# Fetching the experts' rows inside the next attention, and splitting the experts' first layer into halves

### What is the reference?

```python
x = x + _L0_xattn_ref(_layernorm(x), ctx, ctx, ...)           # 16 heads of 64, causal
x = x + _L0_ffn_ref(_layernorm(x), Wg, alpha, ln_w, ln_b, fc1_w, fc1_b, fc2_w, fc2_b)
x = x + _L1_xattn_ref(_layernorm(x), ctx, ctx, Wq, Wk, Wv, Wo) # banded, |i - j| <= 128
x = x + _L1_ffn_ref(_layernorm(x), ...)

# _L0_ffn_ref: 8 experts, the best two of each row count, hidden width 1024
for e in range(8):
    hdn = _layernorm(xf, ln_w[e], ln_b[e])
    a = gelu(hdn @ fc1_w[e] + fc1_b[e])
    y = a @ fc2_w[e] + fc2_b[e]
    out = out + y * comb[:, e:e + 1]
```

### Which lines change?

The experts end when their results are stored. The 32 gathers move into the second attention: eight at its start for batch 0, and for each later batch four in each of two rounds of the batch before; the mix and the statistics of that batch follow two rounds later. The weight and slot tables live on through the attention. The attention makes K of its first pair and V of the first four tiles ahead of the turned inputs and Q. The experts' first layer splits weights (ScalarE hi, VectorE lo, in four parts between the activations of the block before) and inputs (VectorE), and makes three single-pass products for each full-precision one. The small tables are fetched ahead of the two weight matrices, and the first-layer weights' buffer is reloaded once it is split.

```diff
-def attention(nc, m, tag, w_dram, wo_dram, biases, blocks_of, mask, rows=None, after_loads=None):
+def attention(nc, m, tag, w_dram, wo_dram, biases, blocks_of, mask, rows=None, after_loads=None, made=None):
...
+    returning = made is not None
...
-    CT_AT, UT_AT = (2, 3), (4, 5)
+    CT_AT, UT_AT = (2, 3), ((5, 6) if returning else (4, 5))
+    GATHER_AT, MIX_AT = (0, 1), (2, 3)
...
+        if returning:
+            jobs += [("K", 0)] + [("V", unit) for unit in range(TPB)] + [("UT", 0, 0), ("UT", 0, 1), ("Q", 0)]
+        else:
+            jobs += [("UT", 0, 0), ("UT", 0, 1), ("K", 0), ("Q", 0)]
...
+                def gather(b, ts):
+
+                    ge(pool, x_mixed, TPB * b)
+                    for t in ts:
+                        for choice in range(2):
+                            tile = TPB * b + t
+                            pool.indirect_dma_start(back[:, choice, t, :], None, made,
+                                                    bass.IndirectOffsetOnAxis(ap=m.slot[:, choice, tile:tile + 1], axis=0)) \
+                                .then_inc(gathered[t], 16)
...
+                if returning:
+                    gather(0, range(TPB))
...
+                    if returning and b + 1 < B and p in GATHER_AT:
+                        gather(b + 1, range(2 * GATHER_AT.index(p), 2 * GATHER_AT.index(p) + 2))
...
+                def mix_of(b, ts):
+
+                    for t in ts:
+                        dve.wait_ge(gathered[t], 32 * (b + 1))
+                        tile = TPB * b + t
+                        dve.scalar_tensor_tensor(m.x[:, tile, :], back[:, 0, t, :], m.weight[:, 0, tile:tile + 1], m.x[:, tile, :],
+                                                 ALU.mult, ALU.add).then_inc(x_half, 1)
+                    dve.wait_ge(x_half, TPB * b + ts[-1] + 1)
+                    for t in ts:
+                        tile = TPB * b + t
+                        dve.scalar_tensor_tensor(m.x[:, tile, :], back[:, 1, t, :], m.weight[:, 1, tile:tile + 1], m.x[:, tile, :],
+                                                 ALU.mult, ALU.add).then_inc(x_mixed, 1)
+                    dve.wait_ge(x_mixed, TPB * b + ts[-1] + 1)
+                    for t in ts:
+                        chain.inc(dve.bn_stats(m.bn[:, TPB * b + t, :], m.x[:, TPB * b + t, :]))
...
+                if returning:
+                    unit_lo_of(0)
+                    k_of(0)
+                    unit_lo_of(1)
+                    unit_lo_of(2)
+                    mix_of(0, range(TPB))
...
+                        if returning:
+                            if p in MIX_AT:
+                                g = MIX_AT.index(p)
+                                mix_of(b + 1, range(2 * g, 2 * g + 2))
...
                     if 2 <= j + 2 < E:
-
-                        sp.wait_ge(h_done, NF * (j + 1))
+                        if j >= 2:
+                            sp.wait_ge(y_ready, j - 1)
+                        g.load_small(sp, j + 2)
+                        sp.wait_ge(w1_ready, HALF * (j + 1))
                         g.load_w1(sp, j + 2)
                         sp.wait_ge(o_done, NF * (j + 1))
                         g.load_w2(sp, j + 2)
...
-                    pool.wait_ge(h_done, NF * (j - 1))
+
+                    pool.wait_ge(y_ready, j - 3)
+                    pool.indirect_dma_start(g.small[:, j % 4, :], None, g.small_dram, index) \
+                        .then_inc(g.small_fetched[j % 4], 16)
+                    pool.wait_ge(w1_ready, HALF * (j - 1))
                     pool.indirect_dma_start(g.w1[:, par, :], None, g.w1_dram, index).then_inc(g.w1_fetched[par], 16)
                     pool.wait_ge(o_done, NF * (j - 1))
                     pool.indirect_dma_start(g.w2[:, par, :], None, g.w2_dram, index).then_inc(g.w2_fetched[par], 16)
...
+                def split_w1(j, c):
+                    if c == 0:
+                        g.wait_w1(act, j)
+
+                        ge(act, h_done, NF * (j - 1))
+                    act.activation(w1_hi[:, j % 2, :, 2 * c:2 * c + 2, :], raw1[:, j % 2, :, 2 * c:2 * c + 2, :],
+                                   ACT.Copy).then_inc(w1_hi_ready, 1)
...
                     for s in range(NF):
                         gelu(j, s)
+                        if j + 1 < NBLOCK and s % 2 == 1:
+                            split_w1(j + 1, s // 2)
...
                     for k in range(KD):
-                        last = pe.matmul(h_ps[n % 4][:, 0:BLOCK], raw1[:, j % 2, k, s, :], t32[:, j % 2, k, :],
-                                         start=(k == 0), stop=(k == KD - 1))
+                        for i, (w, t) in enumerate(((w1_hi, t_hi), (w1_hi, t_lo), (w1_lo, t_hi))):
+                            last = pe.matmul(h_ps[n % 4][:, 0:BLOCK], w[:, j % 2, k, s, :], t[:, j % 2, k, :],
+                                             start=(k == 0 and i == 0), stop=(k == KD - 1 and i == 2))
```

More of the change, by code:

```diff
@@ L80, in __init__ @@
         self.consts = sb("consts", [P, 3], F32)
+        self.weight, self.slot = sb("weight", [P, 2, NT], F32), sb("slot", [P, 2, NT], U32)
 class Experts:
@@ L88, in __init__ @@
         self.u = sb("g_u", [P, NT, D], F32)
-        self.weight, self.slot = sb("g_weight", [P, 2, NT], F32), sb("g_slot", [P, 2, NT], U32)
         self.owner = sb("g_owner", [P, OVER], U32)
@@ L411, in __init__ @@
         self.bo_loaded = sem("bo_loaded")
-def attention(nc, m, tag, w_dram, wo_dram, biases, blocks_of, mask, rows=None, after_loads=None):
+class Rows:
+    def __init__(self, sem, sb, x_dram, ctx_dram, bo_dram):
+        self.x_dram, self.ctx_dram, self.bo_dram = x_dram, ctx_dram, bo_dram
+        self.c = sb("c_rows", [P, TPB, D], F32)
+        self.bo = sb("bo", [P, D], F32)
+        self.x_loaded, self.c_loaded = ([sem(f"{n}_loaded{b}") for b in range(B)] for n in ("x", "c"))
+        self.bo_loaded = sem("bo_loaded")
+def attention(nc, m, tag, w_dram, wo_dram, biases, blocks_of, mask, rows=None, after_loads=None, made=None):
     first = rows is not None
+    returning = made is not None
     N = B * NP
@@ L446, in attention @@
     which = {Q: 0, K: 1, V: 2}
-    CT_AT, UT_AT = (2, 3), (4, 5)
+    CT_AT, UT_AT = (2, 3), ((5, 6) if returning else (4, 5))
+    GATHER_AT, MIX_AT = (0, 1), (2, 3)
     def v_units(n):
-        return range(TPB) if n == 0 else range(TPB + n - 1, min(TPB + n, N))
+        if n == 0:
+            return range(0 if returning else TPB)
+        return range(TPB + n - 1, min(TPB + n, N))
     def queue():
@@ L486, in attention @@
         uT_hi, uT_lo = sb("uT_hi", [P, 2, KD, S], F32R), sb("uT_lo", [P, 2, KD, S], F32R)
-        u = sb("u", [P, 2, D], F32)
+        u = m.causal_mask[:, :].rearrange("p (i d) -> p i d", d=D) if returning else sb("u", [P, 2, D], F32)
         col = {n: sb(n, [P, TPB], F32) for n in ("veps", "r0", "t1", "t2", "t3", "rstd")}
@@ L501, in attention @@
         z_hi, z_lo = sb("z_hi", [P, S], F32R), sb("z_lo", [P, S], F32R)
+        back = sb("back", [P, 2, TPB, D], F32) if returning else None
         s_ps = [ctx.enter_context(nc.psum_tensor(f"{tag}_s{i}", [P, 2, BANK], F32)) for i in range(2)]
@@ L519, in attention @@
         o_done, x_added = sem("o_done"), sem("x_added")
+        gathered = [sem(f"gathered{t}") for t in range(TPB)] if returning else None
+        x_half, x_mixed = sem("x_half"), sem("x_mixed")
         def bank_of(*job):
@@ L671, in _ @@
                     b, p = divmod(n, NP)
-                    if p == UT_AT[0] - 2 and b + 1 < B:
+                    if p == (MIX_AT[1] + 1 if returning else UT_AT[0] - 2) and b + 1 < B:
                         root_of(b + 1)
@@ L763, in _ @@
                 unit_hi_of(1)
[L764 to L769, removed]
+                if returning:
+                    k_of(0)
+                    unit_hi_of(2)
+                    for unit in range(TPB):
+                        v_of(unit)
+                    ut_of(0, 0)
+                    ut_of(0, 1)
+                else:
+                    ut_of(0, 0)
+                    ut_of(0, 1)
+                    if biased:
+                        act.wait_ge(bias_ready, 1)
+                    k_of(0)
+                    unit_hi_of(2)
                 q_of(0)
@@ L910, in after_batch @@
                     statistics_of(b)
+                def mix_of(b, ts):
[12 more added lines that the diff above has]
+                        chain.inc(dve.bn_stats(m.bn[:, TPB * b + t, :], m.x[:, TPB * b + t, :]))
+                    if ts[-1] == TPB - 1:
+                        chain.wait()
+                        for t in range(TPB * b, TPB * b + TPB):
+                            chain.inc(dve.bn_aggr(m.mv[:, t, :], m.bn[:, t, :]))
+                        chain.wait()
+                        variance_of(b)
                 if first:
@@ L914, in _ @@
                     statistics_of(0)
-                variance_of(0)
+                if returning:
+                    unit_lo_of(0)
+                    k_of(0)
```

(94 more changed lines are left out.)

5 lines of the change are left out of this document (removed).

### What did one profiled run look like?

The page is one execution under the profiler, slowest core; times in us unless marked ns, Lnnn a source line. Parts: engine busy times, 40 slices in busy tenths (PEclk is TensorE's granted clock), DMA queues, the critical chain, the costliest instruction groups (busy, mean ns, idle before and its releaser), DMA issues. The chain is left out here.

```text
span 1589.2 us, 24988 instructions
## 1 busy us (share of the span) xinstructions
PE 1338.5 (84%) x8579; PEld 1104.6 (70%) x8579; DVE 907.3 (57%) x2631; ACT 721.3 (45%) x1900; POOL 452.4 (28%) x568
## 2 busy tenths in 40 slices
PE   5899999999966089999999912889999999996786
PEld 4677777777755078899999911667777778774554
DVE  4787887877775000101101025678778787786776
ACT  4556666566642022222222202446666566664653
POOL 2633223232221700021121152542222222222352
PEclk9999999999995589999999965899999999997798
DMA  6530000000002225554555323100000000002000
GB/s 136 143 106 1 15 1 2 1 2 1 1 20 95 103 91 184 169 188 173 187 185 177 133 84 95 40 1 1 1 1 2 2 1 2 1 1 61 1 27 27
DMA packets 60660, 97.78 MB, mean 62 GB/s; under 512 B 27037, under 2 KB 50490, under 8 KB 54554
## 3 DMA queue, kind: packets, MB, share of 16 engines
q1 hardware_dynamic: 48634, 53.62, 11.0%
q0 software_dynamic: 8112, 41.91, 7.4%
q10 hardware_dynamic: 3792, 0.67, 0.3%
HBM read 83.86 MB, written 19.45 MB: 65 GB/s over the span
## 5 line engine op out<-in xcount | busy, mean ns | idle before, releaser
L649 POOL TENSOR_TENSOR att_probs<-att_probs,att_rsum 128x384 f32<-128x384 f32 x320 | 216.7, 698 | 608.1 <-DVE att_rsum L876 607.5
L734 ACT ACTIVATE att_probs<-att_s,att_negmax 128x256 f32<-128x256 f32 (+3 forms) x512 | 264.8, 527 | 171.5 <-DVE att_negmax L871 171.4
L1409 ACT ACTIVATE ex_a<-ex_h,g_small 128x256 f32<-128x256 f32 x184 | 87.3, 474 | 324.8 <-PE ex_h L1480 324.8
L1428 DVE TENSOR_SCALAR ex_t<-ex_t,g_small 128x256 f32<-128x256 f32 x46 | 22.9, 539 | 350.1 <-DMA g_small<-small_rows,g_owner 189.1
L1480 PE MATMUL ex_h<-ex_t,g_w 128*128 128x256 f32 x736 | 209.2, 408 | 1.1 <-DVE ex_t L1428 1.1
L1071 PE MATMUL att_ring<-ident,att_probs 128*128 128x128 f32 x1280 | 176.8, 280 | 22.7 <-DVE att_pT L895 11.9
L1480 PEld LDWEIGHTS ex_h<-ex_t,g_w 128*128 128x128 f32 x736 | 190.6, 331 | 6.5 <-DVE ex_t L1428 1.5
L1493 PE MATMUL ex_y<-g_w,ex_a 128*128 128x256 f32 x736 | 188.6, 379 | 0.0
L1071 PEld LDWEIGHTS att_ring<-ident,att_probs 128*128 128x128 f32 x1280 | 137.2, 141 | 65.3 <-issue 33.1
L1088 PE MATMUL att_ring<-att_pT,att_v 128*64 128x256 f32 (+1 forms) x1536 | 154.1, 350 | 0.0
L1493 PEld LDWEIGHTS ex_y<-g_w,ex_a 128*128 128x128 f32 x736 | 143.2, 195 | 14.3
(11 more groups left out here) (292 smaller groups left out, 2692.6 us busy)
## 6 DMA issues: line engine op xcount, KB each, us to landing
g_w<-in_L_ffn_fc_w SPq DMA_DIRECT2D x16, 1024.0 KB, 5.2
ex_rows<-sent_rows SPq DMA_DIRECT2D x23, 256.0 KB, 2.9
made_rows<-ex_y SPq DMA_DIRECT2D x23, 256.0 KB, 2.1
x_sb<-in_x SPq DMA_DIRECT2D x4, 512.0 KB, 5.9
out<-x_sb SPq DMA_DIRECT2D x4, 512.0 KB, 2.9
sent_rows<-in_x SPq DMA_DIRECT2D x1, 1792.0 KB, 22.1
c_rows<-in_ctx SPq DMA_DIRECT2D x3, 512.0 KB, 5.2
g_small<-small_rows SPq DMA_DIRECT2D x8, 134.0 KB, 5.5
```

The costliest lines, as they stand in the source:

```text
L649: pool.tensor_tensor(prob_tile(j, h), prob_tile(j, h), rsum[:, j, h:h + 1].to_broadcast([P, width[j]]), ALU.mult).then_inc(pool_norm_ready, 1)
L734: act.activation(prob_tile(j, h), s_ps[i % 2][:, h, 0:width[j]], ACT.Exp, bias=negmax[:, j, h:h + 1], accum_out=sums[:, j, h:h + 1], scale ...
L1409: act.activation(a_sb[:, n % RING, :], h_ps[n % 4][:, 0:BLOCK], ACT.Gelu_apprx_tanh, bias=g.b1(j, s)).then_inc(a_ready, 1)
```

### How fast was the old version?

| | us |
|---|---|
| time, median of 3 runs (1589.21 to 1592.63) | 1592.23 |
| time of the profiled execution | 1591.12 |
| its span | 1589.2 |
| TensorE busy in 560 to 930 us (experts) | 351.49 of 370 |
| TensorE busy in 930 to 1000 us (rows back, attention starts) | 15.70 of 70 |
| TensorE busy in 1000 to 1380 us (second attention) | 356.55 of 380 |
| VectorE busy in the same three stretches | 36.83, 32.85, 301.35 |
| ScalarE busy in the same three stretches | 88.76, 11.86, 221.30 |
| last statistics of the mixed rows begin, second attention's first weight load issued | 969.36, 973.01 |
| idle time before the experts' hidden products, in all | 1.1 |

### Faster or slower?

The kernel now needs 3.1% less time.

The changed kernel takes 1541.99 us (median of 4 runs, 1539.1 to 1545.68) against 1591.28 us (1589.21 to 1592.63) for the kernel before: a ratio of 0.9693, 95% interval 0.9669 to 0.9717, 49 us less. The profiled execution took 1541.94 us, its span is 1540.2 us.

| stretch, us | before | after | difference |
|---|---|---|---|
| start of the program to the experts' first hidden product | 562.47 | 566.77 | +4.3 |
| to the start of the last run of output products | 354.33 | 315.36 | -39.0 |
| to the second attention's first scores | 73.66 | 42.59 | -31.1 |
| to the adapters' first split of weights | 463.75 | 480.98 | +17.2 |
| to the end | 134.99 | 134.50 | -0.5 |

The account below looks back on a forecast made before the run. TensorE was taken to set the experts' pace, with a hole behind them where it idles. Savings of 40 + 34 + 4 less costs of 6 and 1 made 71 us: 1521 us, between 1503 and 1550.

Parts of the forecast that it names:

- The split first layer: Experts' first layer: six single-pass products replace two full-precision ones per strip, saving 0.22 us in each of 184, about 40 us.
- The hole: Between experts and second attention's first scores, where TensorE idles: 67 us falls to about 33 us, giving about 34 us.
- the barrier: Border between the experts and the second attention, ahead of the first eight gathers: costs about 3 us.
- the rest: Behind the first batch's mix and statistics, before the first scores: root, normalisation, turning and Q take 12 us.
- V ahead of the rounds: Second attention: V, taken out of the first round, gives about 4 us more.
- The start: Ahead of the experts' first hidden product: the first split costs 1 us.
- The mix inside the attention: Second attention: other batches' mix and statistics move onto VectorE while TensorE is nearly full; charged 6 us for three batches.
- The rival: Experts: ScalarE waits for next block's weights, 6 us late in 15 blocks, costing 90 us, about 1611 us; slower 0.03.

### Why was the prediction right, and where its sizes were off?

The prediction was 1521 us, between 1503 and 1550, faster; measured were 1541.99 us. The direction and both mechanisms held: 39 us came from the experts' first layer and 31 us from the hole behind the experts. The gain was 49 and not 71 us, mainly because the second attention gave 17 us back, where 2 were forecast (6 for the mix less 4 for V). Run alone, the split first layer took the kernel from 1590.68 to 1552.82 us and the returning rows only to 1578.76 us; the ratios multiply to 0.9689, and the whole change has 0.9693, so the parts do not disturb each other.

Point by point:

- **The split first layer** was put at 40 us, from 0.22 us in each of 184 strips: six single-pass products at 0.12 us in place of a hidden product of 0.93 us, the output product as before. The trace shows just that, a strip of 1.58 instead of 1.81 us. That would be about 42 us; measured are 39 us less from the first hidden product to the last run of output products. TensorE waited 11.1 instead of 6.7 us for the rows of the first blocks, which the forecast did not count.
- **The hole** was put at 34 us less and gave 31. Four terms were forecast behind the experts: 3 us for the barrier, 12 for eight gathers, 5 for the mix and statistics, 12 for the rest (32 us; the forecast says "about 33"). The last three were right: 12.3, 4.8 and 11.5 us. What was mis-sized is the first, "the barrier costs about 3 us": from the landing of the last store to the attention's first instruction it is 7.8 us, and 6.35 of them are GpSimd's DRAIN at the end of the experts. In the kernel before, that instruction lasted 24.18 us, but beside the last gathers and the mix.
- **V ahead of the rounds** was put at 4 us. The two rounds (a round is one pair of heads) that held V before fell from 17.65 and 18.96 to 15.15 and 16.44 us, 5 us together. But with the split layer alone, where the second attention is the old one, they took 17.54 and 16.00 us, so V gave between 2 and 5 us.
- **The start** was put at 1 us more and took 4.3. The split of the first block's inputs costs 1.2 us (from the load of the first rows to the first hidden product 6.09 instead of 4.90 us). Another 1.6 us arise where GpSimd sends the rows out: beside VectorE's first split of weights two of its 32 indirect transfers took 1.74 and 1.72 us to issue instead of 0.96, and the next one starts 2.05 and 2.02 us later instead of 1.27. All four kernels with the split layer show this, the two without it do not. The remaining 1.5 us lie in the first attention, which ended at 469.88 us before and at 471.44 us after, and between 468.66 and 472.73 us in the other runs' traces: that is within what the runs differ by.
- **The mix inside the attention is the step that failed**: "where TensorE is nearly full; I charge 6 us for three batches". From the first to the last low half of Q the rounds took 421.5 us before and 439.4 us after, 17.8 us more; with the 2 to 5 us that V gave, 20 to 23 us fall to the moved mix, its statistics and the later start of the next batch's inputs. The forecast moved 15 us of work onto VectorE (5 us in each of three batches), charged 6 and named no wait behind that number; by the busy shares (TensorE 357 of 380 us, VectorE 301) most of the work seems to fit beside TensorE. But the mix was put at the end of a round, between VectorE's last copy and the next round's first maximum, and there TensorE and ScalarE wait for VectorE. TensorE's wait for VectorE's copies ahead of the output projection grew from 10.6 to 24.4 us. The waits had a second price: behind three of them, of 2.3 to 2.9 us, in batches 1 and 2, TensorE's granted clock fell from 1.00 to 0.50 (1.2 GHz) for 3.4 us each, where the kernel before kept 1.00, and the mix rounds there are about 3.4 us longer than the delay alone explains. No run tells the clock's share apart from the delay's.

That this is the cause, and that it is the place and not the amount, two runs show. With the mix of batches 1 to 3 cut to one column and its statistics left out, all gathers and waits kept, the kernel took 1525.67 us, 16 us less than the changed one: so the gathers on GpSimd, their traffic and the waits for them are not it. With the same products at full width, put singly where VectorE sat idle for 0.5 to 0.7 us waiting for TensorE or ScalarE, it took 1529.63 us, 12 us less; the two mix rounds of a batch were 13.31 and 13.98 us, as short as with one column, instead of 15.50 and 17.58 us, TensorE's wait was 12.9 us, and its clock stayed at 1.00 through batches 1 to 3. So 12 us of the kernel's time, of the 17 that the attention lost, are the price of where the products stood, the fallen clock included. The rest goes with what stayed at the round's end (the row statistics), the shift by one round of the next batch's normalisation, and the first rounds; it was not taken apart.

The Trainium skill, "Perfetto Trace Analysis", section "Optimization Strategies", says that when the matmul engine idles waiting for others, it is the engines that block the critical path that should be made better. The trace agrees: TensorE's idle time of 24.4 us names VectorE's copies, an engine whose busy share alone did not look like the limit.

The rival, that ScalarE would wait for the next block's first-layer weights, did not come: fetches landed later (7.4 us instead of 5.5), but ScalarE's idle time before its 88 splits is 0.0 us: a block of eight strips at 1.58 us left time for both. The wait that did grow is another one, TensorE's for the blocks' rows, by 4.4 us.

### What carries over to other kernels?

Work moved from a serial stretch into a busy loop is not free just because its engine has idle time there: ask at which place of that engine's order the loop waits for it. At the end of a round, ahead of the result that the others wait for, two products of two tiles and their statistics cost all of their time, and more where TensorE's clock fell behind the wait; cut into pieces of 0.47 us and put ahead of the engine's own waits, the same products cost nothing that the rounds of batch 1 show. So read the idle times of the engine in one ordinary round before choosing the place, and size the pieces by them.

A border between two parts of a program is as long as the last engine's end of it. Work that is taken away from there can uncover a time that it hid: here 6.35 us of GpSimd's DRAIN, which in the kernel before ran beside the last gathers and the mix.

### What did the hardware show?

- Every eighth word: ScalarE's split of the raw weights, which reads 512 elements per partition with a step of eight, takes 1183 ns, where its copies of 128x512 packed elements out of PSUM take 600 ns (there the memory differs too, not only the step); VectorE's subtraction with the same step takes 1.11 us, and the same subtraction of packed operands 0.69 us. In the steady blocks it cost nothing, since both engines had the time. The groups of VectorE inside the experts, kernel after:

```profile
L1532 DVE TENSOR_TENSOR ex_w_lo<-g_w,ex_w_hi 128x512 fp32r<-128x512 f32 x88 | 97.6, 1109 | 99.6 <-ACT ex_w_hi L1488 96.0
...
L1526 DVE TENSOR_TENSOR ex_t_lo<-ex_t,ex_t_hi 128x512 fp32r<-128x512 f32 x23 | 15.9, 692 | 0.8
```

- The Trainium skill, "SBUF — State Buffer", section "Door 1: The DMA port swizzle (why `[64,N]` ≈ `[32,N]`)", says that accesses within one 16-byte line run at full bandwidth and each that crosses into a new line pays. Steps of 32 bytes cross at each element, and the 1.11 against 0.69 us agree in direction; the page gives no number for these engines.
- Changing between full-precision and single-pass products costs TensorE nothing that the trace shows: a strip of four full-precision records 0.22 us apart and six single-pass products 0.12 us apart takes 1.58 us, their sum.
- The change from the experts to the attention took 9.9 us from the last VectorE result: 2.1 us for the last store, 6.35 us for GpSimd's DRAIN, the rest for the meeting of the engines and the clearing of semaphores. The DRAIN took 6.35 us there in all four runs in which the rows return in the attention, and 24.18 us in both in which 32 gathers stand ahead of it, 9.0 us of them after the last gather was issued. What sets its length was not tried. In the kernel before, the same border took 3.3 us from the last VectorE result (969.74 to 973.01), 2.0 us of it until GpSimd's DRAIN ended.
- TensorE's granted clock fell to 0.50 for 3.4 us behind waits of 2.9 us (1113.75, 1227.48), 4.0 us (666.79) and one of 2.3 us (1096.42); behind another of 2.3 us (1211.74) it did not.
